# Experts taken two by two as 16 doubles of 128 hidden units with a mask, in a graph layer with a routed feed-forward part

### Which function is being tuned?

```python
xf = x.reshape(-1, D)                           # 3125 x 256, layer-normed
logits = xf @ router_w.T + router_b             # 32 experts
idx = jnp.argmax(logits, axis=-1)
h = jnp.einsum('nd,ndh->nh', xf, jnp.take(W1, idx, axis=0)) + jnp.take(b1, idx, axis=0)
h = jax.nn.relu(h)                              # 64 hidden units
out = jnp.einsum('nh,nhd->nd', h, jnp.take(W2, idx, axis=0)) + jnp.take(b2, idx, axis=0)
out = jax.nn.relu(out)                          # added to x
```

### What was edited?

Expert 2s and expert 2s+1 become one double of 128 hidden units, so W1 has 16 blocks of 256 columns and W2 16 blocks of 128 rows. The pairs are now of doubles and tiles: 25 + 16 - 1 = 40, ten groups of four. A table `expert_at` with the expert of each place, the same on all partitions, is made by 25 matmuls, seven copies on ScalarE and a reduction on VectorE. For each pair VectorE multiplies the hidden units by a mask (unit's expert equals the row's expert). b2 is no longer a row of W2: a second matmul adds it, with a 0/1 matrix of rows and experts and b2 split in three bf16 parts. The relu and the addition to the tile are one instruction. `inv_i` is computed before the pairs' facts and not after them, and the waits that tied GpSimd's gathers and stores to the groups' progress are gone.

```diff
...
-NPAIR = NT + X - 1
-BIG = 3.0e38
+SUP = X // 2
+NPAIR = NT + SUP - 1
...
-OUT_AT = {0: 6, 2: 7, 4: 8, 7: 9, 9: 10, 12: 11, 14: 12, 17: 13, 19: 14}
 HOT_PARTS = ((0, 12), (12, 20), (20, NT))
-LEAD = 10
+PARTS = 3 * X
+SPREAD_BANKS = (0, 1, 2, 3, 5, 0, 1)
...
-            eng.dma_start(acc_raw[:, 0:X * KD * H], w1_t).then_inc(done, 16)
-            eng.dma_start(b1_sb, b1_t).then_inc(done, 16)
+            eng.dma_start(w1_sb, w1_t).then_inc(done, 16)
+            eng.dma_start(units, b1_t).then_inc(done, 16)
         def load_second(eng, done):
             eng.dma_start(w2_sb, w2_t).then_inc(done, 16)
+            eng.dma_start(b2_raw, b2_t).then_inc(done, 16)
...
             for t in range(NT):
                 n = moved(t)
-                if t >= LEAD and (t - LEAD) % FT == 0:
-                    pool.wait_ge(f_hid, (t - LEAD) // FT + 1)
                 g.indirect_dma_start(token[0:n, t, 0:2 * D], None, rows_d,
                                      bass.IndirectOffsetOnAxis(ap=inv_i[0:n, t:t + 1], axis=0)).then_inc(landed[t // 2], 16)
...
                     lasts = nc.values_load_multi_w_load_instructions(last_i[0:1, t:min(t + FT, NT)], engines=(pool.engine,), min_val=1, max_val=NPAIR)[1]
-                if t in OUT_AT:
-                    pool.wait_ge(f_hid, OUT_AT[t])
                 pool.wait_ge(f_y, lasts[t % FT])
                 pool.sem_inc(f_due, 1)
...
             def load_w1(g):
-                experts = row_values(act, pair_i[0:1, 0, FT * g:FT * (g + 1)], X - 1, CLAMPED)
+                experts = row_values(act, pair_i[0:1, 0, FT * g:FT * (g + 1)], SUP - 1, CLAMPED)
                 if g >= 2:
                     act.wait_ge(f_hid, g - 1)
                 for f in range(FT):
-                    s.copy(f_w[:, g % 2, f, :], w1_flat[:, ds(experts[f] * (KD * H), KD * H)]).then_inc(f_w1, 1)
+                    s.copy(f_w[:, g % 2, f, :], w1_sb[:, ds(experts[f] * (KD * P), KD * P)]).then_inc(f_w1, 1)
                 return experts
             def keep_turned(g):
                     s.copy(xts[:, t * D:(t + n) * D], ps[6 + j][:, 0:n * D]).then_inc(f_xt, n)
             experts = {}
-            for g in range(2):
-                experts[g] = load_w1(g)
+            experts[0] = load_w1(0)
+            for c, bank in enumerate(SPREAD_BANKS):
+                n = min(FT, NT - FT * c) * P
+                act.wait_ge(pairs_done, c + 2)
+                s.copy(expert_at[:, FT * P * c:FT * P * c + n], ps[bank][:, 0:n]).then_inc(experts_copied, 1)
+            experts[1] = load_w1(1)
             keep_turned(0)
             for g in range(NG):
                 act.wait_ge(f_hid, g + 1)
                 if g >= 2:
                     act.wait_ge(f_out, FT * (g - 1))
                 for f in range(FT):
-                    s.activation(f_hts[0:H, g % 2, f, :], ps[4 + g % 2][0:H, f * P:(f + 1) * P], ACT.Relu,
+                    s.activation(f_hts[:, g % 2, f, :], ps[4 + g % 2][:, f * P:(f + 1) * P], ACT.Relu,
                                  bias=b1_sb[:, ds(experts[g][f], 1)]).then_inc(f_relu, 1)
...
-                ins.then_inc(inverted, 1)
+                ins.then_inc(ranked, 1)
                 pe.wait_ge(pairs_spread, 1)
-                t_.matmul(ps[FT][:, 0:4 * NPAIR], ones_pp[0:NPAIR, :], spread[0:NPAIR, :, :].rearrange("p c j -> p (c j)"),
+                t_.matmul(ps[FT][:, 0:3 * NPAIR], ones_pp[0:NPAIR, :], spread[0:NPAIR, :, :].rearrange("p c j -> p (c j)"),
                           start=True, stop=True)
-                t_.matmul(ps[FT][:, 4 * NPAIR:4 * NPAIR + NT], ones_pp[0:NPAIR, :], ends[0:NPAIR, :],
+                t_.matmul(ps[FT][:, 3 * NPAIR:3 * NPAIR + NT], ones_pp[0:NPAIR, :], ends[0:NPAIR, :],
                           start=True, stop=True).then_inc(pairs_done, 1)
+                pe.wait_ge(pairs_spread, 2)
+                for c, bank in enumerate(SPREAD_BANKS):
+                    if bank in SPREAD_BANKS[0:c]:
+                        pe.wait_ge(experts_copied, SPREAD_BANKS.index(bank) + 1)
+                    for t in range(FT * c, min(FT * c + FT, NT)):
+                        ins = t_.matmul(ps[bank][:, t % FT * P:(t % FT + 1) * P], expert_b[:, t:t + 1].to_broadcast([P, P]), identb[:, :],
+                                        start=True, stop=True)
+                    ins.then_inc(pairs_done, 1)
...
                 def hidden(g, tiles):
                     if g > 0:
                         pe.wait_ge(f_xt, min(FT * g + FT, NT))
+                    if g == 1:
+                        pe.wait_ge(experts_copied, len(SPREAD_BANKS))
                     if g >= 2:
                         pe.wait_ge(f_relu, FT * (g - 1))
                     for f in range(FT):
                             pe.wait_ge(f_xt, f + 2)
                         pe.wait_ge(f_w1, FT * g + f + 1)
                         for k in range(KD):
-                            ins = t_.matmul(ps[4 + g % 2][0:H, f * P:(f + 1) * P], f_w[:, g % 2, f, k * H:(k + 1) * H],
+                            ins = t_.matmul(ps[4 + g % 2][:, f * P:(f + 1) * P], f_w[:, g % 2, f, k * P:(k + 1) * P],
                                             xts[:, ds(tiles[f] * D + k * P, P)], start=k == 0, stop=k == KD - 1)
                     ins.then_inc(f_hid, 1)
                 def outer(g, experts):
                     for f in range(FT):
-                        pe.wait_ge(f_relu, FT * g + f + 1)
+                        pe.wait_ge(f_masked, 2 * (FT * g + f) + 2)
                         if g >= 2:
-                            pe.wait_ge(f_read, FT * (g - 2) + f // 2 * 2 + 2)
-                        t_.matmul(ps[g % 2 * 2 + f // 2][:, f % 2 * D:(f % 2 + 1) * D], f_hts[:, g % 2, f, :],
-                                  w2_sb[:, ds(experts[f] * D, D)], start=True, stop=True).then_inc(f_out, 1)
+                            pe.wait_ge(f_y, FT * (g - 2) + f // 2 * 2 + 2)
+                        place = ps[g % 2 * 2 + f // 2][:, f % 2 * D:(f % 2 + 1) * D]
+                        t_.matmul(place, f_hts[:, g % 2, f, :], w2_sb[:, ds(experts[f] * D, D)], start=True, stop=False)
+                        t_.matmul(place, hot_rows[:, g % 2, f, :], b2_parts, start=False, stop=True).then_inc(f_out, 1)
...
-                at = floor_of_tiles(full, seg_end, at)
-                at = o.mark(d.scalar_tensor_tensor(split, full, float(P), seg_end, ALU.mult, ALU.is_lt))
+                last_of = seg_end.rearrange("p (s j) -> p s j", j=2)[:, :, 1]
+                v.wait_ge(ranked, 4)
+                inv_at = o.mark(d.tensor_scalar(inv_f, ps[3][:, NT:2 * NT], float(P), None, ALU.mult))
+                v.wait_ge(o.sem, inv_at)
+                d.tensor_tensor(inv_i[:, :], inv_f, ps[3][:, 0:NT], ALU.add).then_inc(inv_ready, 1)
+                at = floor_of_tiles(full, last_of, at)
...
-                v.wait_ge(inverted, 1)
-                at = o.mark(d.tensor_scalar(inv_f, ps[3][:, NT:2 * NT], float(P), None, ALU.mult))
-                d.tensor_tensor(inv_i[:, :], inv_f, ps[3][:, 0:NT], ALU.add).then_inc(inv_ready, 1)
...
+                at = o.mark(d.tensor_scalar(place_no, iota[:, 0:NT], float(P), part_col[:, :], ALU.mult, ALU.add))
+                v.wait_ge(o.sem, at)
+                at = o.mark(d.tensor_tensor(behind, seg_end.unsqueeze(1).to_broadcast([P, NT, X]),
+                                            place_no.unsqueeze(2).to_broadcast([P, NT, X]), ALU.is_le))
+                v.wait_ge(pairs_done, 1)
+                known = ps[FT][:, 0:3 * NPAIR].rearrange("p (c j) -> p c j", j=NPAIR)
+                o.mark(d.tensor_copy(pair_i[:, :, :], known[0:1, 0:2, :]))
+                o.mark(d.tensor_scalar(last_i[0:1, :], ps[FT][0:1, 3 * NPAIR:3 * NPAIR + NT], 1.0, None, ALU.max))
+                v.wait_ge(ffn_loaded, 32)
+                o.mark(d.tensor_scalar(unit_of, known[:, 2, :], half_col, None, ALU.add))
+                at = o.mark(d.tensor_scalar(row_of, known[0:PARTS, 2, :], even_col[0:PARTS, :], next_col[0:PARTS, :], ALU.is_equal, ALU.mult))
+                v.wait_ge(o.sem, at)
+                v.sem_inc(pairs_ready, 1)
+                at = o.mark(d.tensor_reduce(expert_f, behind, AX.X, ALU.add))
+                v.wait_ge(o.sem, at)
+                d.tensor_scalar(expert_b, expert_f, 1.0, None, ALU.add).then_inc(pairs_spread, 1)
                 o.mark(d.tensor_scalar(beyond[:, :], part_col[:, :], float(LAST), float(BEYOND), ALU.is_ge, ALU.mult))
-                v.wait_ge(o.sem, o.at)
                 v.wait_ge(inv_ready, 1)
                 at = o.mark(d.tensor_scalar(out_i[:, :], inv_i[:, :], -1.0, float(N - 1), ALU.mult, ALU.add))
                 v.wait_ge(o.sem, at)
                 o.mark(d.tensor_tensor(edge_i[:, :], out_i[:, NT - 1:NT], beyond[:, :], ALU.add))
-                v.wait_ge(pairs_done, 1)
-                known = ps[FT][:, 0:4 * NPAIR].rearrange("p (c j) -> p c j", j=NPAIR)
-                o.mark(d.tensor_copy(pair_i[:, :, :], known[0:1, 0:2, :]))
```

(157 more changed lines are left out.)

### What did one profiled run look like?

How to read it: one execution, slowest core, us unless ns; L and a number is a source line. 1 busy time by engine, 2 the same in 40 slices (tenths; PEclk the granted TensorE clock), 3 DMA queues, 4 the chain that set the end, 5 groups by cost and what they waited for, 6 DMA issues and landing times.

```text
span 620.9 us, 10670 instructions
## 1 busy us (share of the span) xinstructions
PE 532.4 (86%) x3188; PEld 434.7 (70%) x3189; DVE 376.5 (61%) x1406; ACT 204.3 (33%) x411; POOL 431.0 (69%) x448
## 2 busy tenths in 40 slices
PE   0669998998899877899999999999999992489990
PEld 0568896887667665777787778787878761378880
DVE  6899786444333344655656566666666666526882
ACT  6675503100033001123434243424242440155430
POOL 6777777777777777777777777777777730474662
PEclk9979999999999988999999999999999996599995
DMA  8984333333333354334454445444454539473221
GB/s 277 268 257 135 103 105 99 102 102 99 105 105 101 103 164 136 102 112 149 131 158 140 145 135 153 144 142 144 141 152 133 150 94 267 112 211 111 78 87 40
DMA packets 41363, 85.24 MB, mean 137 GB/s; under 512 B 10794, under 2 KB 23019, under 8 KB 41108
## 3 DMA queue, kind: packets, MB, share of 16 engines
q0 software_dynamic: 21920, 60.90, 33.8%
q1 hardware_dynamic: 18372, 22.95, 11.9%
q10 hardware_dynamic: 1008, 0.65, 0.3%
HBM read 71.66 MB, written 12.81 MB: 136 GB/s over the span
## 4 chain that ended last, share of the span: by engine, by line
PE 61%; POOL 11%; DVE 10%; DMA 8%; issue 6%; ACT 1%; DVEq 0%; POOLq 0%; ACTq 0%
PE ps L935 24%; PE ps L997 12%; PE ps L986 7%; POOL gath L592 6%; DMA gath<-xn_d,src_i 5%; POOL both L639 3%; PE ps L1212 3%; PE ps L1203 3%; PE ps L963 2%; POOL acc_raw L592 2%; PE ps L952 2%; PE ps L1020 1%; PE ps L973 1%; DVE raw_stats L1320 1%; PE ps L896 1%
## 5 line engine op out<-in xcount | busy, mean ns | idle before, releaser
L592 POOL DMA_INDIRECT gath<-xn_d,src_i x263 | 253.1, 962 | 80.2 <-issue 67.4
L935 PE MATMUL ps<-wmat,gath 128*128 128x80 f32 (+1 forms) x1052 | 155.3, 287 | 14.7 <-DMA gath<-xn_d,src_i 13.9
L935 PEld LDWEIGHTS ps<-wmat,gath 128*128 128x128 f32 x1052 | 139.2, 194 | 33.2 <-DMA gath<-xn_d,src_i 20.1
L1390 DVE TENSOR_TENSOR wmat<-hit,wts 128x576 f32<-128x576 f32 (+1 forms) x98 | 62.2, 634 | 131.1 <-PE ps L935 130.9
L592 POOL DMA_INDIRECT acc_raw<-xn_d,src_i x96 | 95.4, 993 | 29.3 <-issue 21.3
L1415 DVE TENSOR_TENSOR acc_raw<-acc_raw,ps 128x144 f32 (+1 forms) x392 | 88.6, 267 | 41.7 <-PE ps L935 40.0
L935 PE MATMUL ps<-wmat,acc_raw 128*128 128x144 f32 x512 | 75.8, 292 | 7.5 <-DMA acc_raw<-xn_d,src_i 3.4
L935 PEld LDWEIGHTS ps<-wmat,acc_raw 128*128 128x128 f32 x512 | 68.4, 190 | 15.3 <-issue 8.1
L997 PE MATMUL ps<-wk_et,acc_raw 128*128 128x256 f32 (+1 forms) x200 | 52.2, 384 | 0.6 <-DVE acc_raw L1415 0.6
L997 PE MATMUL ps<-wq_wv,acc_raw 128*128 128x256 f32 (+1 forms) x200 | 52.1, 384 | 0.0
L639 POOL DMA_INDIRECT both<-rows_d,inv_i x25 | 24.1, 963 | 38.1 <-DVE inv_i L1690 30.8
(11 more groups left out here) (232 smaller groups left out, 723.1 us busy)
## 6 DMA issues: line engine op xcount, KB each, us to landing
rows_d<-both SPq DMA_DIRECT2D x24, 256.0 KB, 2.4
gath<-xn_d,src_i POOLq DMA_INDIRECT x263, 2.8
both<-in_x SPq DMA_DIRECT2D x24, 128.0 KB, 3.3
both<-in_x SPq DMA_DIRECT2D x4, 640.0 KB, 9.7
xn_d<-both SPq DMA_DIRECT2D x4, 640.0 KB
acc_raw<-in_w_t SPq DMA_DIRECT2D x1, 2080.0 KB
acc_raw<-in_w_t SPq DMA_DIRECT2D x1, 2048.0 KB, 7.4
acc_raw<-xn_d,src_i POOLq DMA_INDIRECT x96, 2.8
```

The costliest lines, as they stand in the source:

```text
L592: g.indirect_dma_start(place_of(n), None, table, bass.IndirectOffsetOnAxis(ap=src_i[:, n:n + 1], axis=0)).then_inc(done, 16)
L935: ins = t_.matmul(ps_edge[quarter][:, m * w:(m + 1) * w], place_of(n)[:, m * P:(m + 1) * P], wmat_tiles[:, k, 0:w], start=k == pair[0], st ...
L1390: d.tensor_tensor(made, hit[:, :, 0:width(q)].unsqueeze(2).to_broadcast([P, w, B, width(q)]), wts[:, :, cut].rearrange("p b t -> p t b").u ...
```

### How long did it take before?

| | |
|---|---|
| time, median of 3 runs | 623.42 us (623.18 to 624.23) |
| profiled execution: its time, its span | 622.7 us, 620.9 us |
| PE busy | 532.4 us (86%) |
| PEld (weight loads) busy | 434.7 us (70%) |
| DVE busy | 376.5 us (61%) |
| POOL busy | 431.0 us (69%) |
| ACT busy | 204.3 us (33%) |

### What was expected?

The prediction took TensorE to lead behind the last gather, with VectorE about abreast. From 623.4 us it took 11.7 us for fewer groups and 3 us for the finish, and added 3.5 us for the late start: 612.2 us, range 606 to 618.

### What happened to the run time?

Run time went down by 2.4%.

The changed kernel took 607.91 us (median of four runs, 607.24 to 612.39) beside 623.3 us for the kernel before: a ratio of 0.9761, 95% interval 0.9733 to 0.9789. Run again it took 607.6 us beside 623.67 us, a ratio of 0.9741 (0.971 to 0.9772). The profiled execution took 607.92 us, its span is 606.1 us.

What follows compares the result with a forecast made beforehand.

Steps and rivals of the forecast that it cites:

- the late start: Start of the pairs: the table of experts ahead of the first hidden group delays them about 4 us; 3.5 us charged.
- TensorE's work: Behind the last gather: seven outer and five hidden groups take 26.6 us for 38.3 us, 11.7 us saved.
- The estimate for the outer group: TensorE, outer layer: four added bf16 passes of 256 columns at 0.13 us each make a group 2.45 us.
- the 1.9 us that were put in: TensorE, hidden layer: a group should stay near 1.9 us, since its moving columns stay.
- VectorE's pair: VectorE's row mask, unit masking and add with relu: 1.05 us a pair, 4.2 us a group, abreast of TensorE's 4.35 us.
- The 2 us that it was to end behind TensorE: End of the pairs: the interleaved finish leaves VectorE about 2 us behind TensorE for 5 us, 3 us saved.
- The time behind the last addition: End of the kernel: the 10.4 us behind the last addition stay.
- the stores end near 597 us: GpSimd: 24 stores need about 32 us behind the last gather, ending near 597 us, just under the pairs' end.
- Recovers little: Gathers' index: about 1 us earlier, it recovers little of the late start, as TensorE rather than the gathers then leads.
- The way to a slower kernel: VectorE: four waits make a pair take 1.7 us, 68 us from 547, ending near 628 us; slower was given 0.04.

### Why was the prediction right, and where it was wrong?

**The cause of the gain is the number of groups: ten for fourteen.** The changed kernel with 56 pairs again, sixteen of them empty, took 622.63 us, no different from the kernel before (0.9986, interval 0.9964 to 1.0008), where with 40 pairs it took 607.6 us on the same chip. The prediction said that TensorE, which never paused behind the last gather, would do 26.6 us of work there for 38.3 us; it did 25.1 us. Direction and main mechanism were right. The forecast of 612 us was 4 us too high: counted from the end of routing it saved 11.2 us, and the trace shows 16.0 us. Of these 4.8 us, 3.8 us are the late start and 1.5 us TensorE's work; about half a microsecond behind the last addition goes the other way.

- **The late start of the pairs was charged 3.5 us and cost nothing at the end; this is the step that failed.** The prediction held that TensorE would lead once the table of experts stood ahead of the pairs, so that its late start would come back in full. The first hidden group started 23.7 us behind the end of routing for 22.2 us before. With the making of the table taken out (masks without experts) it started 3.0 us earlier, yet the kernel took 606.95 us beside 607.6 us, not 604.4 us. The gathers come one every 1.25 us, a group's four tiles take 5.0 us, and TensorE's own work on an early group is 4.8 us, so an earlier start runs into them: TensorE stood for gathers that had not landed (0.66 and 0.53 us), and its last matmul came only 0.9 us earlier than in a second execution of the changed kernel, whose first group ran at the same half granted clock. This rest was lost at GpSimd, whose 50 transfers ran end to end with and without the table and ended at the same time. In that second execution TensorE did lead, with no wait for a gather behind its first hidden group, and the end came 85.0 us behind routing for 84.8 us in the first: who leads there does not set the end.
- **TensorE's work behind the last gather was put 1.5 us too high.** The estimate for the outer group was 2.45 us and it took 2.17 us: the four W2 products 0.43 us each for 0.48 us, the b2 product 0.11 us for 0.13 us. The hidden group took 1.79 us for the 1.9 us that were put in. The Trainium skill, TensorE: Matmul & The Clock Gate, "LDWEIGHTS (loading the stationary operand)", says that the time of a weight load goes by its columns. In the traces the mean load rose from 143 ns with 64 columns to 191 ns with 128, by a third and not twofold; it lies under the matmuls, and the group as a whole became no longer.
- **VectorE's pair was put at 1.05 us and took 0.76 us.** It is therefore not abreast of TensorE but waits for it (8.8 us ahead of its additions). The 2 us that it was to end behind TensorE came out all the same (1.96 us), but not for the reason given: the last four additions start 0.65 us apart, each waiting for the one before. The estimate of 1.05 us came near the sum of the mean durations, 254 + 345 + 418 = 1017 ns, but starts lie only 0.17, 0.26 and 0.33 us apart. The Trainium skill, Perfetto Trace Analysis, "Optimizing Scalar/DVE Operations", puts it so that the profiled time of an instruction holds a part that overlaps the next one; this trace agrees, with 0.76 us between the starts of two pairs for 1.02 us of durations. A rate is to be read from start to start.
- **The time behind the last addition was to stay at 10.4 us and took 10.9 us.** GpSimd's 25 gathers and 25 stores now run from 533.63 to 597.56 us with 0.2 us of idle time above the 0.3 us between any two, and two stores stand behind the last addition. The prediction had the stores end near 597 us, which they did, but put the pairs' end behind them; the pairs ended first, at 595.19 us.

**GpSimd's row of transfers sets the end now.** Its first gather starts 12.3 us behind routing, the 50 transfers take 63.9 us, and the span ends 8.5 us behind the last: the whole 84.8 us. In the kernel before the row started at 13.6 us and took 78.7 us, 14.4 us of it in waits. So of the 16.0 us gained 14.8 us are a shorter row, which the pairs no longer hold up, and 1.2 us its earlier start. The pairs end just in time for the last two stores; by this trace faster pairs alone could bring 0.2 us more, and without the table TensorE's last matmul came 0.7 us earlier for an end 0.1 us earlier.

**The early index is worth about 1 us, and the GpSimd waits that were taken out nothing measurable while there are 56 pairs.** With only these two parts the kernel before took 622.35 us beside 623.07 us (0.9979, 0.9957 to 1.0); its trace is 1.0 us shorter behind routing, and its first gather starts 1.2 us earlier. Put late again in the changed kernel, the index starts the gathers 1.0 us later, counted from routing, and the end came 1.7 to 1.9 us later in the trace, 0.7 us of which is one slow gather. "Recovers little", as the prediction had it, missed this: GpSimd's row has no slack in the changed kernel. What the waits on the groups' progress would cost with 40 pairs is not shown, as no run kept them there; that fewer groups alone give the whole gain is therefore not shown either.

**The mask, the second matmul for b2, the table and the joined relu and addition cancel about out.** With 56 pairs all of them are in, the index and the freed stores too, and the time was 0.9986 of the kernel before. What they made possible is that two experts share a pair.

The way to a slower kernel that the prediction named, VectorE at 1.7 us a pair for its four waits, did not come near: 0.76 us.

Left open is what a shorter row would bring: no run took a transfer out of it. With the index put late again the row ended 1.7 to 1.9 us later behind routing, and the kernel's end went with it.

### What carries over to other kernels?

Where ragged groups of rows are matched with tiles, the number of pairs is tiles plus groups minus one, and merging groups two by two behind a mask pays as soon as the pair's price hardly rises: here a group of four went from 3.8 us to 3.97 us while their number fell by four in fourteen. Before a delay at the start of a stage is charged to the end, look for a later wait on something that the delay doesn't move (here gathers that come one every 1.25 us, and the stores behind them); it swallows the delay. Take an engine's rate from the distance of starts and not from mean durations, and once the bounding engine is relieved, count the whole row of the next one, here 50 indirect transfers end to end, 63.9 us.

### What did the runs show of the hardware?

- A hidden group of 16 matmuls with 128 moving columns took 1.89 us with weights of 64 columns and 1.79 us with weights of 128, both at a granted clock of 1.00: twice the units for no more time.
- The granted clock rose at different moments in two executions of the same changed kernel: the first hidden group ran at 1.00 in one (2.05 us) and at 0.50 to 0.53 in the other (3.78 us), behind the same work, 25 table matmuls and eight turnings. From routing to the end they took 84.8 and 85.0 us, so a group at half clock cost at most 0.2 us at the end.
- GpSimd's indirect transfers stood at least 0.30 us apart in all seven traces, also where nothing was waited for. A gather took 0.95 us, so 1.25 us from start to start, and 50 gathers and stores without a wait took 63.9 us.
